# Expert units of two independent 128-row parts, and converting copies on GpSimd, in a decoder layer with a routed feed-forward

**Profile.** The page is one execution under the profiler, slowest core; times in us unless marked ns, Lnnn a source line. Parts: engine busy times, 40 slices in busy tenths (PEclk is TensorE's granted clock), DMA queues, the critical chain, the costliest instruction groups (busy, mean ns, idle before and its releaser), DMA issues.

```text
span 652.4 us, 19740 instructions
## 1 busy us (share of the span) xinstructions
PE 524.9 (80%) x6501; PEld 428.8 (66%) x6501; DVE 516.5 (79%) x1574; ACT 459.6 (70%) x1013; POOL 485.1 (74%) x668
## 2 busy tenths in 40 slices
PE   0699999999989456988888888788789899999910
PEld 0288888878879445666566666565567788887810
DVE  3788898898886567686968898898777966678994
ACT  4887899898983655767757778766646455566855
POOL 5799788878788464655677889988457788878862
PEclk9799999999999858899988999999679999999975
DMA  5922222222123514364510101000033143355432
GB/s 163 268 24 25 26 26 20 24 24 24 23 36 87 186 80 163 147 235 163 204 53 20 36 26 42 21 25 25 26 106 98 59 118 90 91 152 155 137 94 79
DMA packets 108117, 55.44 MB, mean 85 GB/s; under 512 B 70624, under 2 KB 98848, under 8 KB 108032
## 3 DMA queue, kind: packets, MB, share of 16 engines
q1 hardware_dynamic: 98992, 25.46, 17.6%
q10 hardware_dynamic: 4496, 19.02, 7.4%
q0 software_dynamic: 4544, 9.84, 4.3%
HBM read 21.25 MB, written 33.05 MB: 83 GB/s over the span
## 4 chain that ended last, share of the span: by engine, by line
PE 32%; DVE 23%; issue 16%; ACT 14%; POOL 12%; DMA 1%; DVEq 1%; SPq 0%; ACTq 0%; POOLq 0%
PE PS L1052 8%; POOL prod L813 3%; PE PS L1163 3%; ACT W_raw L1646 2%; ACT prod L1654 2%; POOL ys L940 2%; PE PS L1174 2%; PE PS L1262 2%; DVE W_raw L2358 2%; PE PS L1354 2%; PE PS L1371 2%; DVE PS L1986 2%; PE PS L1373 1%; ACT X L1575 1%; PE PS L1372 1%
## 5 line engine op out<-in xcount | busy, mean ns | idle before, releaser
L1052 PE MATMUL PS<-prod,ident 128*128 128x144 f32 x1024 | 133.6, 289 | 7.1 <-DVE hctx L1963 6.8
L1052 PEld LDWEIGHTS PS<-prod,ident 128*128 128x128 f32 x1024 | 127.8, 191 | 14.9 <-issue 9.7
L813 POOL TENSOR_TENSOR prod<-prod,v 128x2048 f32<-128x2048 f32 x32 | 117.5, 3673 | 13.8 <-ACT prod L1471 13.8
L2249 DVE TENSOR_REDUCE m<-PS 128x8 f32<-128x1024 f32 x64 | 77.9, 1216 | 26.7 <-PE PS L1174 26.4
L940 POOL DMA_INDIRECT ys<-W_raw,ids x78 | 76.8, 985 | 23.6 <-issue 19.6
L1174 PE MATMUL PS<-prod 49*128 49x128 bf16 x1024 | 65.0, 232 | 27.2 <-issue 14.0
L880 POOL DMA_INDIRECT xs<-Y,spot_u x64 | 64.2, 1003 | 23.2 <-issue 14.7
L1986 DVE TENSOR_REDUCE PS<-pair_sq 128x128 f32<-128x1024 f32 (+1 forms) x44 | 74.8, 1700 | 0.9 <-ACT pair_sq L1536 0.9
L1646 ACT ACTIVATE W_raw<-PS 128x1024 f32<-128x1024 f32 x64 | 65.8, 1028 | 11.7 <-PE PS L1179 11.6
L2358 DVE SCALAR_TENSOR_TENSOR W_raw<-PS,W_raw 128x512 f16<-128x512 f32 x78 | 52.0, 688 | 26.1 <-ACT W_raw L1711 25.5
L1174 PEld LDWEIGHTS PS<-prod 49*128 49x128 bf16 x1024 | 41.8, 101 | 46.7 <-issue 19.8
(11 more groups left out here) (336 smaller groups left out, 1538.2 us busy)
## 6 DMA issues: line engine op xcount, KB each, us to landing
xs<-pad ACTq DMA_DIRECT2D x16, 1152.0 KB, 4.8
Y<-xs SPq DMA_DIRECT2D x39, 144.0 KB
W_raw<-in_L_ffn_W_dram SPq DMA_DIRECT2D x1, 2048.0 KB
shuffle<-hctx SPq DMA_DIRECT2D x32, 64.0 KB, 3.0
Y<-shuffle SPq DMA_DIRECT2D x32, 64.0 KB, 1.8
cs<-in_ctx_dram SPq DMA_DIRECT2D x8, 256.0 KB, 3.4
W_raw<-ys SPq DMA_DIRECT2D x8, 256.0 KB
pair_sq<-ys SPq DMA_DIRECT2D x8, 256.0 KB
```

The lines of the kernel that those rows point to most:

```text
L813: pool.tensor_tensor(rows[:, :, 0:D].rearrange("p t (d h) -> p t d h", d=HD), a.broadcast_to((P, H, HD, H)), v.broadcast_to((P, H, HD, H)) ...
L1052: last = pe.matmul(PS[:, 6, 0:TC], ident[:], prod2[:, i % 2, TC * t:TC * (t + 1)], start=(t == 0), stop=(t == H - 1))
L2249: dve.tensor_reduce(half_heads(m2[:], a), banks(a).rearrange("p r (g t) -> p r g t", t=P), AX.X, ALU.max).then_inc(max_done, 1)
```

**Starting point.**

| what | value |
|---|---|
| median of 3 runs | 655.65 us (653.28 to 657.25) |
| the profiled execution's own time | 654.18 us |
| its span | 652.4 us |
| TensorE busy | 524.9 us (80%) |
| VectorE busy | 516.5 us (79%) |
| GpSimd busy | 485.1 us (74%) |
| ScalarE busy | 459.6 us (70%) |
| mean granted TensorE clock | 0.928 |

**Reference program.**

```python
def proj(x, W, b):                      # cross-attention, 16 heads of 8
    y = jnp.einsum('bsd,ed->bse', x, W) + b
    return y.reshape(B, -1, H, hd).transpose(0, 2, 1, 3)
scores = jnp.einsum('bhqd,bhkd->bhqk', qh, kh) / jnp.sqrt(hd)
...
logits = jnp.einsum('bsd,ed->bse', tgt, Wr) + br
top_v, top_i = jax.lax.top_k(logits, 2)
top_w = jax.nn.softmax(top_v, axis=-1)
...
h = jnp.einsum('bsd,efd->bsef', tgt, W1) + b1      # F = 512
h = jax.nn.relu(h)
o = jnp.einsum('bsef,edf->bsed', h, W2) + b2
tgt2 = jnp.einsum('bsed,bse->bsd', o, router_w)
return _layer_norm(tgt + tgt2, gamma, beta)        # and the layer's own norm after it
```

**Change tried.** A unit still has 256 rows, but is made of two parts of 128, each with its own first row and its own expert in the table (`part_tab`). The number of units becomes ceil((64 + 7) / 2) = 36 for 39; 16 of them, for 13, come from the first table. Each unit is loaded by two DMAs of 128 rows, and row p of a part goes to partition p, where two neighbouring rows went to one partition. `up` does its products for each part by itself, 24 matmuls of 128 columns for 12 of 256; `down` takes its expert by part; TensorE loads two owners from the table for a unit. The tables are computed for 32 and 40 parts. With 36 units the row work that is hung on the last units (from unit 25 on, before from 26) has two iterations fewer (11 for 13), and the calls that fell out of the loop stand behind it. In cross-attention GpSimd's four conversions from fp32 to bf16 in each batch are `tensor_copy` for `tensor_scalar` with 1.0.

```diff
-    NU = 2 * NT * T // U + E - 1
-    FULL_UNITS = -(-(2 * NT * FULL - E * (U - 1)) // U)
-    NUS = (FULL_UNITS, NU - FULL_UNITS)
-    SEEN_UNITS = max(2 * NT * SEEN // U + E - 1, FULL_UNITS + E)
...
+    NU = -(-(2 * NT * T // P + E - 1) // 2)
+    FULL_UNITS = -(-(2 * NT * FULL - E * (P - 1)) // P) // 2
+    NPS = (2 * FULL_UNITS, 2 * (NU - FULL_UNITS))
+    SEEN_UNITS = -(-max(2 * NT * SEEN // P + E - 1, NPS[0] + E) // 2)
...
-                row = sp.value_load(unit_tab[0:1, 0, j:j + 1], min_val=0, max_val=UNUSED)
-                sp.dma_start(xu[j % XD], xs[bass.ds(row, U), :].rearrange("(p s) r -> p s r", s=2)).then_inc(unit_in[j % XD], 16)
+                for s in range(2):
+                    row = sp.value_load(part_tab[0:1, 0, 2 * j + s:2 * j + s + 1], min_val=0, max_val=UNUSED)
+                    sp.dma_start(xu[j % XD][:, s, :], xs[bass.ds(row, P), :]).then_inc(unit_in[j % XD], 16)
...
                         for s in range(first, end, by):
-                            ch(pool.tensor_scalar(slots(i, side, s, s + 1)[:, :, 0, :],
-                                                  heads(qk_rest[:, side]), 1.0, None, ALU.mult))
+                            ch(pool.tensor_copy(slots(i, side, s, s + 1)[:, :, 0, :], heads(qk_rest[:, side])))
...
-                pe.wait_ge(unit_in[j % XD], 16 * (j // XD + 1))
+                pe.wait_ge(unit_in[j % XD], 32 * (j // XD + 1))
...
-            def up(j, e):
+            def up(j, owners):
...
                 for c in range(FC):
-                    h = PS[:, 2 * (j % 2) + c // 2, (c % 2) * U:(c % 2 + 1) * U]
-                    w_hi = W1_hi[:].rearrange("p (e c) f -> p e c f", e=E)[:, bass.ds(e, 1), c, :]
-                    w_lo = W1_lo[:].rearrange("p (e c) f -> p e c f", e=E)[:, bass.ds(e, 1), c, :]
-                    pe.matmul(h, w_hi, x_hi, start=True, stop=False)
-                    pe.matmul(h, w_hi, x_lo, start=False, stop=False)
-                    last = pe.matmul(h, w_lo, x_hi, start=False, stop=True)
+                    for s, e in enumerate(owners):
+                        tokens = slice(s * P, (s + 1) * P)
+                        h = PS[:, 2 * (j % 2) + c // 2, (c % 2) * U:(c % 2 + 1) * U][:, tokens]
+                        w_hi = W1_hi[:].rearrange("p (e c) f -> p e c f", e=E)[:, bass.ds(e, 1), c, :]
+                        w_lo = W1_lo[:].rearrange("p (e c) f -> p e c f", e=E)[:, bass.ds(e, 1), c, :]
+                        pe.matmul(h, w_hi, x_hi[:, tokens], start=True, stop=False)
+                        pe.matmul(h, w_hi, x_lo[:, tokens], start=False, stop=False)
+                        last = pe.matmul(h, w_lo, x_hi[:, tokens], start=False, stop=True)
...
-            def down(j, e):
+            def down(j, owners):
...
-                for s in range(2):
+                for s, e in enumerate(owners):
...
-                owner_of[j] = pe.value_load(unit_tab[0:1, 1, j:j + 1], min_val=0, max_val=E - 1)
-                up(j, owner_of[j])
+                owners_of[j] = [pe.value_load(part_tab[0:1, 1, n:n + 1], min_val=0, max_val=E - 1)
+                                for n in (2 * j, 2 * j + 1)]
+                up(j, owners_of[j])
...
             unit_out(NU - 1)
+            normalise(1)
             squares_of(3)
...
-                step(dve.tensor_tensor(pasts, per_unit_no(numbers, g), per_unit(ends[:, s], g), ALU.is_ge))
+                step(dve.tensor_tensor(pasts, per_part_no(numbers, g), per_part(ends[:, s], g), ALU.is_ge))
...
-            third_stats(4)
-            join_third(4)
+            center_rows(3)
+            widen(2)
+            sum_rows(4)
+            scale_rows(3)
+            finish(2)
             center_rows(4)
-            finish(2)
             sum_rows(5)
+            widen(3)
             scale_rows(4)
-            widen(3)
             center_rows(5)
```

More of the change, by code:

```diff
@@ L36, in decoder_layer @@
     CAP = B * P
-    NU = 2 * NT * T // U + E - 1
-    FULL_UNITS = -(-(2 * NT * FULL - E * (U - 1)) // U)
-    NUS = (FULL_UNITS, NU - FULL_UNITS)
-    SEEN_UNITS = max(2 * NT * SEEN // U + E - 1, FULL_UNITS + E)
-    FULL_AT = 2 * NT * FULL // U + E - 1
-    KNOWN_AT = 2 * NT * KNOWN // U + E - 1
+    NU = -(-(2 * NT * T // P + E - 1) // 2)
+    FULL_UNITS = -(-(2 * NT * FULL - E * (P - 1)) // P) // 2
+    NPS = (2 * FULL_UNITS, 2 * (NU - FULL_UNITS))
+    SEEN_UNITS = -(-max(2 * NT * SEEN // P + E - 1, NPS[0] + E) // 2)
+    FULL_AT = -(-(2 * NT * FULL // P + E - 1) // 2)
+    KNOWN_AT = -(-(2 * NT * KNOWN // P + E - 1) // 2)
     UNUSED = E * B * P
@@ L348, in decoder_layer @@
         identh = sb("identh", [P, P], F16)
-        unit_no = sb("unit_no", [P, NUS[1]])
+        part_no = sb("part_no", [P, NPS[1]])
         expert_row = sb("expert_row", [P, E])
@@ L359, in decoder_layer @@
         done = sb("done", [P, SEGS[0] * E])
[L360 to L365, removed]
+        owner = sb("owner", [P, NPS[1]])
+        wrapped = sb("wrapped", [P, NPS[1]])
+        in_use = sb("in_use", [P, NPS[1]])
+        row_f = sb("row_f", [P, NPS[1]])
+        part_tab = sb("part_tab", [P, 2, 2 * NU], I32)
         ids = sb("ids", [P, KD, 2], I32)
@@ L391, in decoder_layer @@
         late = pair_sq[:].rearrange("p a b -> p (a b)")
-        pasts_at = (past[:], rows2[:, 5 * NT:5 * NT + NUS[1] * SEGS[1] * E])
+        pasts_at = [rows2[:, 5 * NT:5 * NT + n * s * E] for n, s in zip(NPS, SEGS)]
         zb = [home[:, NT * n:NT * (n + 1)].rearrange("p (i d) -> p i d", i=TB) for home in (rows2, late) for n in range(4)]
@@ L638, in _ @@
             sp.wait_ge(tab_ready, 1)
-            for j in range(NUS[0]):
+            for j in range(FULL_UNITS):
                 load_unit(j)
@@ L643, in _ @@
             sp.wait_ge(tab_ready, 2)
-            for j in range(NUS[0], NU):
+            for j in range(FULL_UNITS, NU):
                 load_unit(j)
@@ L740, in _ @@
             pool.iota(unused_ids[:], pattern=[[U, NU], [P, 2]], base=2 * B * P, channel_multiplier=1).then_inc(route_consts, 1)
-            pool.iota(unit_no[:], pattern=[[1, NUS[1]]], base=0, channel_multiplier=0,
+            pool.iota(part_no[:], pattern=[[1, NPS[1]]], base=0, channel_multiplier=0,
                       allow_small_or_imprecise_dtypes=True).then_inc(route_consts, 1)
@@ L1394, in _ @@
             after(pe, p_ready, 2 * B)
-            owner_of = {}
+            owners_of = {}
             for j in range(NU):
-                if j == NUS[0]:
+                if j == FULL_UNITS:
                     pe.wait_ge(tab_ready, 2)
-                owner_of[j] = pe.value_load(unit_tab[0:1, 1, j:j + 1], min_val=0, max_val=E - 1)
-                up(j, owner_of[j])
+                owners_of[j] = [pe.value_load(part_tab[0:1, 1, n:n + 1], min_val=0, max_val=E - 1)
+                                for n in (2 * j, 2 * j + 1)]
+                up(j, owners_of[j])
                 if j + 2 < NU:
@@ L1407, in _ @@
                 if j > 0:
-                    down(j - 1, owner_of[j - 1])
-            down(NU - 1, owner_of[NU - 1])
+                    down(j - 1, owners_of[j - 1])
+            down(NU - 1, owners_of[NU - 1])
         @block.scalar
@@ L2123, in count_units @@
                 for of, added in numbers:
-                    last = dve.tensor_scalar(of, PS[:, 6, 0:E], 1.0 / U, added - 0.5 + 0.5 / U, ALU.mult, ALU.add)
+                    last = dve.tensor_scalar(of, PS[:, 6, 0:E], 1.0 / P, added - 0.5 + 0.5 / P, ALU.mult, ALU.add)
                     if of is not numbers[-1][0]:
@@ L2133, in count_units @@
                 for of, added in numbers:
-                    step(dve.scalar_tensor_tensor(of, run_first[:], -float(P) / U, of, ALU.mult, ALU.add))
+                    step(dve.tensor_tensor(of, of, run_first[:], ALU.subtract))
                 settle()
-            AT_ALL = (U - 1.0) / U
+            AT_ALL = (P - 1.0) / P
             def mark_seen():
@@ L2143, in table_parts, with per_part_no, per_part @@
             def table_parts(g):
-                n = NUS[g]
-                return (unit_no[:, 0:n], owner[:, 0:n], wrapped[:, 0:n], in_use[:, 0:n], row_f[:, 0:n],
+                n = NPS[g]
+                return (part_no[:, 0:n], owner[:, 0:n], wrapped[:, 0:n], in_use[:, 0:n], row_f[:, 0:n],
                         pasts_at[g].rearrange("p (n s) -> p n s", n=n))
[L2149 to L2155, removed]
+            def per_part_no(numbers, g):
+                return numbers.unsqueeze(2).broadcast_to((P, NPS[g], SEGS[g] * E))
+            def per_part(ap, g):
+                return ap.unsqueeze(1).broadcast_to((P, NPS[g], SEGS[g] * E))
             def reach_ends(g):
@@ L2166, in reach_ends @@
                 step(dve.tensor_reduce(own, pasts, AX.X, ALU.add))
-                step(dve.scalar_tensor_tensor(rows_from[:, s], starts[:, s], -float(U), rows_from[:, s], ALU.mult, ALU.add))
+                step(dve.scalar_tensor_tensor(rows_from[:, s], starts[:, s], -float(P), rows_from[:, s], ALU.mult, ALU.add))
             def find_rows(g):
```

(18 more changed lines are left out.)

**After the run.** Change in run time: +11.2%.

The changed kernel takes 728.88 us (median of 4 runs, 726.76 to 730.41) against 655.41 us: a ratio of 1.1116, 95% interval 1.1081 to 1.1152. The profiled execution spans 725.7 us, for 652.4 before.

A forecast was written before the change was run, and what follows sets the result against it. It took TensorE to bound the expert stage. Stage and tail give 9.6 - 1.8 - 3.9 - 1.5 = 2.4 us, copies 5.6: 655.65 - 2.4 - 5.6 = 647.6 us; predicted 647.5, range 640 to 655.

The forecast's parts named there:

- three units fewer take away 9.6 us: Expert stage: TensorE starts units 3.20 us apart almost without pause, so three units fewer save 3 x 3.20 = 9.6 us.
- 24 narrow matmuls cost what 12 wide ones do: `up` in the expert stage: 24 narrow matmuls take 1.33 to 1.54 us, where twelve wide ones take 1.32 us.
- The second owner's register load costs 0.05 us in a unit: Expert stage: with the second owner's register load, a unit takes 0.05 us more, 1.8 us over 36 units.
- The strongest way to slower: Copy no cheaper; registers and half-sized loads add 9 us, tail and table 5.4: 660 us; slower by over 0.5%: chance 0.08.
- The tail takes 3.9 us more: After the expert stage: two iterations fewer beside the last units leave 3.9 us of VectorE's row work to the tail.
- The larger tables cost 1.5 us: Table computation: four VectorE operations of 1.02 us become about 1.5 times as long, the first table grows: 1.5 us charged.
- The copies take about 300 ns and give 5.6 us: Attention stage: GpSimd copies of about 300 ns replace 543 ns conversions, saving 0.35 us in each of some 16 batches.

**Why the prediction was wrong.**

The main cause. The change made the kernel 73 us slower (728.88 us for 655.41) because each unit of the expert stage took 5.82 us on average where it had taken 3.57, and it did so because TensorE's sequencer could no longer stay ahead of its matmuls. The experts of the two parts sit in two registers. Each has its own address computations, 34 register instructions among a unit's matmuls for 17, and its own load from the table. (The profile shows them in the sequencer's rows: 663 in 39 units before, 1224 in 36 after.) With the first part's register used for both parts, all else as in the changed kernel, the time fell to 648.24 us; with two owner registers put into the kernel before, it rose to 743.31 us, at 5.82 us a unit. Of the difference in the stage, 79.7 us against the version with one owner (209.7 for 130.0 us), the second load costs 15.5 us when it is added alone, and the address computations, added to it, the other 64.2 us. About a third of the latter is the wait for the first owner's load, which the sequencer's lead had covered: at a granted clock of 1.00 the pause between units was 0.25 us with one owner, 0.87 us with a second one loaded and not used, and 1.59 us in the changed kernel.

Point by point:

- "TensorE bounds the stage, and three units fewer take away 9.6 us." Right in itself. With one owner for both parts the 36 units take 130.0 us, where the 39 took 139.1.
- "24 narrow matmuls cost what 12 wide ones do." Right for the matmuls: with one owner they start 0.056 us apart, and a unit takes 3.26 us for 3.20.
- "The second owner's register load costs 0.05 us in a unit." This is the step that failed. The second owner costs 2.2 us in a unit (79.7 / 36), 44 times the figure. It was priced as one load, and without a row: the load and its two checks take 0.65 us of the sequencer (its rows stand from 642.7 to 643.3 for the first, then the second), and the 17 more register instructions were not counted at all. Matmuls with one at the head of their group of three start mostly 0.11 to 0.12 us behind the one before, for 0.056 us; those inside a group mostly leave no mark.
- What the pause of 0.20 us between units had hidden. In the kernel before, the second half of `down` had no register instruction, so the sequencer read the next owner at 547.4 us while those thirteen matmuls still started, one after another, until 548.07. The work on the sequencer was there, and covered. In the changed kernel nothing covers it: 1.59 us lie between two units.
- "The strongest way to slower: registers and half-sized loads add 0.25 us to a unit, 660 us." It named the registers, but its size was a ninth of the 2.2 us.
- "The tail takes 3.9 us more, since two iterations fewer run beside the units." Right: from the last expert matmul to the end 34.3 us for 29.9, and 33.9 in the version with one owner.
- "The larger tables cost 1.5 us." Too small. Its own figure for the second table, four operations of 1.02 us made half as long again, is 2.0 us, and the first comes on top. Measured, the four operations of the second table went from 1.02 to about 1.5 us each, those of the first from 0.37 to 0.69, and the way from the table to the first expert matmul grew from 10.4 to 14.2 us. In the kernel before, two row DMAs in place of one made that way 12.7 us.
- "The copies take about 300 ns and give 5.6 us, 0.35 us in each of some 16 batches, since VectorE and TensorE follow closely." The price is right: 336 ns in the mean (293 in the median) for 543. The total is right too: the kernel before with the copies alone takes 649.96 us, a ratio of 0.9920 (0.9891 to 0.9948). But the way to it is wrong, and that the two numbers agree is luck. Batches are no shorter: 14 of them take 98.9 us with the copies and 99.0 without. One batch, from 334.9 us of the span, took 12.5 us and takes 7.3 with the copies. In it TensorE had waited 2.0 us for GpSimd and then ran at a granted clock of 0.51 from 336 to 345 us; with the copies it waited 0.3 us and the clock stayed at 1.00.

Without its 1.8 us for the register load the prediction's sum gives 645.8 us, and the version with one owner, which has no second load, measured 648.24. The other terms together were 2.4 us off, the copies' term by luck. What made the forecast wrong is the one term that came to 79.7 us instead of 1.8.

Two other rivals fell. That a unit's rows come late: the kernel before with two row DMAs and two table reads for each unit takes 659.42 us in one run, its expert stage 140.0 us. That the clock does it: the granted clock fell to 0.86 to 0.93 in the four stretches of 50 us from 500 to 700 us, where it had been 1.00 from 500 to 620 us. But a unit whose `down` ran at a granted clock of 0.50 (558.7 to 561.7 us), with 0.11 us between starts, took 5.78 us (first matmuls at 556.61 and 562.39), no more than one at 1.00 (5.96 us). Behind the slower matmuls the sequencer had a lead: the owner loads started at 560.9 and 561.5 us, both ahead of the last matmul, at 561.68, and the pause to the next unit was 0.71 us for 1.59.

```profile
561.68 0.31 PE L1374 MATMUL PS<-W_lo,W_raw 128*128 x1
562.39 0.23 PE L1355 MATMUL PS<-W_raw,W_hi 128*128 128x128 f16 x1 [0.40 <-issue]
```

The matmul right behind a register instruction at the head of a group mostly started 0.11 to 0.12 us after the one before it, for 0.056. If it waits for the address that the instruction computes, no row tells that wait apart from the instruction's own time.

What stays open: why one batch of cross-attention in the kernel before met a granted clock of 0.51, beyond the wait of 2.0 us that stands ahead of it; whether an address computation costs by its own execution or by holding back the weight load behind it, and whether both owners read by one instruction, or addresses computed once for a run of units with one expert, would save the three units. Neither of the last two was tried.

**What to carry to other kernels.**

When a change makes an engine address its operands by one more register, list that engine's instructions in order, count register instructions and loads for each iteration, and price them at the pace of the sequencer, not by the busy time of the datapath: here 17 more and one load added 2.2 us to a unit that had taken 3.6 us. In `down` of the changed kernel the 18 register instructions start from 640.4 to 642.6 us, 0.13 us apart in the mean, though each is recorded with 32 or 46 ns. TensorE looked full of matmuls here (80% busy), and they covered a sequencer whose lead was 0.7 us, gained while thirteen matmuls had no register instruction among them. Before making tiles fewer and fuller, count the index work for each: three units fewer shortened the stage by 9.1 us (139.1 to 130.0) where it did not grow, and with a second owner the stage was 70.6 us longer. And when a term of a forecast comes out at its size, look where in the trace it arose: here a gain forecast for every batch came from one.

**What the hardware showed that was not expected.**

- A register instruction between two matmuls is recorded with 32 ns (ALU_OP) or 46 ns (FUSED_REGOPS) in the median. With 17 of them in a unit, as with one owner (612 in 36 units), the matmuls kept 0.056 to 0.057 us from start to start; with 34 the same matmuls took 1.4 us longer (0.73 us from the transposes to the end of `down`, 0.67 us in `up`, against the version with two loads and one owner used).
- The granted clock of TensorE fell behind a wait: in three traces a wait of 1.6 to 2.0 us stood ahead of a granted clock of 0.51 to 0.54 from 336 to 345 us, and that batch of cross-attention took 12.1 to 12.5 us. In the four traces with GpSimd's copies the same wait was at most 1.2 us, the clock stayed at 1.00 and the batch took 6.7 to 8.0 us.
- An owner load with its two checks takes 0.65 us of TensorE's sequencer: 0.30 us, 0.15 us and 0.02 us are recorded, and the rest lies between them.
- Matmuls of 128 columns, each with a weight load of its own (at L1355 288 of each), held 0.056 us from start to start at a granted clock of 1.00 through `up` and `down` of a unit with one owner. In the changed kernel it was 0.085 us in `down` (26 matmuls from 640.54 us, the last starting at 642.66), and with one owner, and so half the register instructions, 0.057 us.
- GpSimd converts 128 x 128 elements from fp32 to bf16 in 336 ns (mean; median 293) by a copy and in 543 ns (mean) by a multiplication with 1.0.
